# A bilinear-interaction kernel: cores take 1,024 rows and 60 pairs in place of 512 rows and all 120

## The diff under test

The 4,096 samples are divided over four groups of two cores, and the 120 pairs over the two cores of a group: a core takes 1,024 samples and 60 pairs. It still loads all 16 fields, each now 1 MB, into five slots that are used again, and the fields come in blocks of four (`B`, `A`, `C`, `D`) that set the order of the pairs. A pair has four blocks of output, each 128 embedding numbers by 512 samples, six matmuls and one PSUM bank; the fourth block of a pair stands behind the first matmuls of the next. A bank is multiplied alone (512 columns), the two blocks of a half get the bias in one operation of 1,024 columns and go out in one store of 512 KB. ScalarE makes the high part of weights and fields, and GpSimd the low part of both, but for the first pairs and the first field. There are 8 warm-up matmuls of 512 columns in place of 19 of 256. The new file also has code that forms a pair from seven products in place of eight; the table that turns it on (`SEVEN_FROM`) is empty, so `FAST` is false for every pair and none of it runs.

```diff
 P = 128
 BATCH, FIELDS, EMBED = 4096, 16, 256
-ROWS = BATCH // CORES
-HALVES = EMBED // P
...
+BATCH_GROUPS, PAIR_GROUPS = 4, 2
+ROWS = BATCH // BATCH_GROUPS
+COLS = ROWS // 2
...
+B, A, C, D = (range(4 * n, 4 * n + 4) for n in range(4))
+BLOCKS_OF_FIELDS = [(0, 1, 3, 2), (1, 3, 2, 0)]
+LOCAL = [[4 * block + n for block in blocks for n in range(4)] for blocks in BLOCKS_OF_FIELDS]
+PAIRS = [(B[i], B[j]) for i in range(4) for j in range(i + 1, 4)]
+PAIRS += [(tail, head) for head in [*A, *C[:2]] for tail in B]
+PAIRS += [(B[i], C[k]) for i, k in [(0, 2), (0, 3), (3, 2), (1, 2), (1, 3), (3, 3), (2, 2), (2, 3)]]
+PAIRS += [(tail, head) for tail in D for head in C]
+PAIRS += [(C[i], C[j]) for i in range(4) for j in range(i + 1, 4)]
+N = len(PAIRS)
+LAST = N - 1
...
+HALF = [0, 0, 1, 1]
+PART = [1, 0, 0, 1]
...
+X_AT = {(0, 1): X12, (0, 0): X11, (1, 0): X21, (1, 1): X22}
+W_BLOCKS, SEVEN = 4, 7
...
+C12, C11, C21, C22 = range(4)
+FIRST_BLOCKS, BLOCKS = (C11, C21, C12, C22), (C11, C12, C21, C22)
+SEVEN_FROM = {}
...
+SPLIT_BASE = {**{B[n]: 7 * n for n in range(4)}, **{D[n]: 7 * n for n in range(4)},
+              **{C[n]: 7 * n for n in range(3)}}
+SPLIT_BLOCKS = 25
+BEFORE = {**{D[n]: B[n] for n in range(4)}, **{C[n]: D[n] for n in range(3)}}
+FIRST_USE = {field: min(n for n, pair in enumerate(PAIRS) if field in pair) for field in range(FIELDS)}
...
+RAW_SLOTS, SPLIT_SLOTS, X_SLOTS = 6, 4, 5
...
+VECTOR_PAIRS = 2
+SUM_LEAD, HI_LEAD, LOAD_LEAD = 3, 2, 7
+X_SLOT = dict(zip([*B, *A, *C, *D], [0, 1, 2, 3, 4, 0, 1, 3, 2, 4, 0, 1, 3, 3, 3, 3]))
+X_SUMS = {}
+X_HI = {1: [(B[1], X11), (B[1], X21)], 2: [(B[1], X12), (B[1], X22)],
+        3: [(B[2], X11), (B[2], X21)], 4: [(B[2], X12), (B[2], X22)],
+        7: [(B[3], X11), (B[3], X21)], 8: [(B[3], X12), (B[3], X22)],
+        34: [(D[0], X11)], 35: [(D[0], X21), (D[0], X12)], 36: [(D[0], X22)],
+        40: [(D[1], X11), (D[1], X21)], 41: [(D[1], X12), (D[1], X22)],
+        44: [(D[2], X11), (D[2], X21)], 45: [(D[2], X12), (D[2], X22)],
+        46: [(C[0], X11), (C[0], X21)], 47: [(C[0], X12), (C[0], X22)],
+        48: [(D[3], X11), (D[3], X21)], 49: [(D[3], X12), (D[3], X22)],
+        51: [(C[1], X11), (C[1], X21)], 52: [(C[1], X12), (C[1], X22)],
+        53: [(C[2], X11), (C[2], X21)], 54: [(C[2], X12), (C[2], X22)]}
+X_LO_VECTOR = {}
+X_LO_GPSIMD = {n: [x for x in blocks if x not in X_LO_VECTOR.get(n, [])] for n, blocks in X_HI.items()}
...
+X_LOADS = {5: [A[1]], 10: [A[2]], 13: [A[3]], 17: [C[0]], 20: [C[1]], 24: [C[2]], 27: [C[3]], 30: [D[0]],
+           38: [D[1]], 42: [D[2]], 46: [D[3]]}
+CHUNK_ENDS = [0, COLS // 2, COLS * 3 // 4, COLS]
+CHUNKS = [slice(a, b) for a, b in zip(CHUNK_ENDS, CHUNK_ENDS[1:])]
...
+    return [(n - 1, C22)] * (n > 0) + [(n, block) for block in blocks[:-1]]
...
+def biased_beside(n):
+    made = [(n - 2, 0)] if n > 1 and FAST[n - 2] else []
+    made += [(n - 1, 1)] if n > 0 else []
+    return made + ([] if FAST[n] else [(n, 0)])
...
+def bank_tenants():
+    free_at, last = [0] * 8, [None] * 8
+    bank, previous = {}, {}
+    step = 0
+    ends = {}
+    def enter(n, what, until):
+        b = min(range(8), key=lambda i: free_at[i])
+        bank[n, what], previous[n, what] = b, last[b]
+        free_at[b], last[b] = until, (n, what)
...
+            for place, block in enumerate(block_order(n)[:-1] if n == LAST else block_order(n)):
+                enter(n, block, step + 2 * place + 5)
+            step += 8
...
+        x_raw = sb("x_raw", [P, X_SLOTS, 4, COLS], F32)
+        x_hi = sb("x_hi", [P, SPLIT_BLOCKS, COLS], F32R)
+        x_lo = sb("x_lo", [P, SPLIT_BLOCKS, COLS], F32R)
+        result = sb("result", [P, RESULT_SLOTS, 2, COLS], F32)
...
-        xw = ctx.enter_context(nc.psum_tensor("xw", [P, PSUM_SLOTS, HALVES, ROWS], F32))
...
+        xw = ctx.enter_context(nc.psum_tensor("xw", [P, 8, COLS], F32))
...
+        def wait_bank(engine, n, what):
+            if PREVIOUS[n, what] is None:
+                return
+            before, was = PREVIOUS[n, what]
+            if was == "corner":
+                engine.wait_ge(corner_copied, FAST_INDEX[before] + 1)
+            else:
+                engine.wait_ge(multiplied, MULTIPLIED_AT[before, was])
...
+            def load_duo(duo):
+                n = 2 * duo
+                if n >= RAW_SLOTS:
+                    wait_w_lo(sp, n + 1 - RAW_SLOTS)
+                at = n % RAW_SLOTS * 8 + 4
...
+                slot = X_SLOT[field]
+                earlier = [f for f in range(field) if X_SLOT[f] == slot]
+                if earlier:
+                    gone = earlier[-1]
+                    heads = [n for n, (_, head) in enumerate(PAIRS) if head == gone]
+                    if heads:
+                        sp.wait_ge(multiplied, max(MULTIPLIED_AT[heads[-1], what] for what in range(4)
+                                                   if (heads[-1], what) in MULTIPLIED_AT))
...
+                sp.dma_start(x_raw[:, slot], x[field - 1]).then_inc(x_loaded[field], 16)
...
+            def store(n, half):
+                sp.wait_ge(biased, BIASED.index((n, half)) + 1)
+                slot = result_slot(n, half)
+                sp.dma_start(out[n, half], result[:, slot]).then_inc(stored[slot], 16)
+            for k in range(2):
+                sp.dma_start(x_raw[:, 0, RAW_OF[FIRST_X[k]]], x_first[k]).then_inc(first_x_loaded[k], 16)
+            for k in range(2, 4):
+                sp.dma_start(x_raw[:, 0, RAW_OF[FIRST_X[k]]], x_first[k]).then_inc(first_x_loaded[k], 16)
+            sp.dma_start(w_raw[:, 8:12], w_second).then_inc(second_w_loaded, 16)
+            load_field(B[1])
+            load_duo(1)
             sp.dma_start(bias_sb[:], bias).then_inc(bias_loaded, 16)
...
+            load_field(B[2])
+            load_duo(2)
+            load_field(B[3])
+            load_field(A[0])
+            for n in range(N):
+                if n % 2 == 0 and n + RAW_SLOTS < N:
+                    load_duo((n + RAW_SLOTS) // 2)
+                for field in X_LOADS.get(n, []):
+                    load_field(field)
+                for made in biased_beside(n):
+                    store(*made)
+            slot = result_slot(LAST, 1)
+            sp.wait_ge(biased, len(BIASED) + 1)
+            sp.dma_start(out[LAST, 1, :, 0], result_block(LAST, C21)).then_inc(stored[slot], 16)
             for c in range(len(CHUNKS) - 1):
-                sp.wait_ge(chunk_biased, c + 1)
-                store(len(UNITS) + c)
...
+            for c in range(len(CHUNKS) - 1):
+                add_bias(LAST, 1, 4 + c)
             act.wait_ge(last_chunk_biased, 1)
...
+            def multiply(n, what):
+                if not FAST[n]:
+                    place = block_order(n).index(what) if what < 4 else what - 1
+                    dve.wait_ge(block_summed, 4 * PLAIN_INDEX[n] + place + 1)
...
+                head = PAIRS[n][1]
+                if n == FIRST_USE[head]:
+                    dve.wait_ge(x_loaded[head], 16)
+                if what == C11 or what == C21 and not FAST[n]:
+                    wait_result_slot(dve, n, HALF[what])
+                nc.vector.tensor_tensor(result_block(n, what), bank(n, what),
+                                        x_raw[:, X_SLOT[head], min(what, 3), columns(n, what)], ALU.mult
+                                        ).then_inc(multiplied, 1)
+            for k in range(2):
+                make_first_w(k)
+                make_x_lo(B[0], FIRST_X[k])
+            for m in FIRST_X[2:]:
+                make_x_lo(B[0], m)
+            make_first_w(2)
+            for n in range(N):
+                blocks, late = block_order(n), n > 0 and FAST[n - 1]
+                if FAST[n]:
...
+                    if n > 0:
+                        multiply(n - 1, C22)
+                    for what in blocks[:-1]:
+                        multiply(n, what)
+                for field, m in X_SUMS.get(n, []):
+                    sum_x(field, m)
+                for field, m in X_LO_VECTOR.get(n, []):
+                    make_x_lo(field, m)
...
+                if VECTOR_PAIRS <= n + HI_LEAD < N:
+                    make_w_lo(n + HI_LEAD)
+                for field, m in X_LO_GPSIMD.get(n, []):
+                    make_x_lo(field, m)
...
-            for _ in range(WARM_UP):
-                nc.tensor.matmul(xw[:, PSUM_SLOTS - 1, 0, 0:WARM_COLUMNS], ones[:, 0:P], ones,
-                                 start=True, stop=True)
...
+            def plain_block(n, what):
+                tail, place = PAIRS[n][0], min(what, 3)
+                wait_bank(pe, n, what)
+                for k in range(2):
+                    m = X_AT[k, PART[place]]
+                    wait_x(tail, m)
+                    done = product(bank(n, what), n, W_OF[HALF[place], k], tail, m, k == 0, k == 1,
+                                   columns(n, what))
+                done.then_inc(block_summed, 1)
...
+            for b in range(8):
```

(144 more changed lines are left out.)

564 lines of the change are left out of this document (318 added, 246 removed).

## What the kernel has to compute

```
# emb (4096, 16, 256), weight (120, 256, 256), bias (120, 256), all float32
row_idx, col_idx = np.triu_indices(16, k=1)
p = emb_inputs[:, row_idx]
q = emb_inputs[:, col_idx]
out = jnp.einsum('bpe,pef->bpf', p, weight) * q + bias   # (4096, 120, 256)
```

## The kernel as it stood

| | before |
|---|---|
| device time, median of 3 | 340.63 us |
| span of the profiled execution (slowest core) | 339.3 us |
| PE busy | 331.6 us (98%) |
| DVE, ACT, POOL busy | 212.9, 166.7, 147.6 us |
| chain of waits, PE's share | 96% |
| HBM read, written by the core | 39.97 MB, 62.91 MB |
| granted TensorE clock, all cores | 0.996 to 1.000 |

### Profiler output for the unedited kernel

One profiled execution on the slowest core, in us unless ns is written; L12 is line 12 of the kernel. 1 busy time (PEld: TensorE's weight loads), 2 busy tenths in 40 slices (PEclk: granted clock), 3 DMA queues, 4 the chain that ended last, 5 costly groups with the idle time before them and its releaser, 6 DMA issues.

```text
span 339.3 us, 4704 instructions; the slowest of 8 cores (337.5 to 339.3 us)
## 1 busy us (share of the span) xinstructions
PE 331.6 (98%) x1471; PEld 273.4 (81%) x1471; DVE 212.9 (63%) x226; ACT 166.7 (49%) x251; POOL 147.6 (43%) x64
## 2 busy tenths in 40 slices
PE   6999999999999999999999999999999999999995
PEld 4788888888888888888888888888888888888884
DVE  2978766566585555556565555556576776768853
ACT  3176454544444455544445555444445554544553
POOL 0145445454444525344453535344344645365420
PEclk9999999999999999999999999999999999999999
DMA  6999999999999999999999999999999999998485
GB/s 173 298 327 338 298 344 295 354 275 357 301 329 328 311 327 321 326 321 319 313 323 299 349 312 333 322 317 329 328 297 327 283 316 277 294 283 303 178 258 178
DMA packets 30408, 103.19 MB, mean 304 GB/s; under 512 B 3376, under 2 KB 4144, under 8 KB 30384
## 3 DMA queue, kind: packets, MB, share of 16 engines
q1 hardware_dynamic: 29952, 102.57, 95.9%
q10 hardware_dynamic: 432, 0.33, 0.5%
HBM read 39.97 MB, written 62.91 MB: 303 GB/s over the span
## 4 chain that ended last, share of the span: by engine, by line
PE 96%; DMA 2%; DVE 1%; SPq 0%; issue 0%; DVEq 0%
PE xw L316 96%; DMA w_raw<-w_head 2%; SPq L190 0%; DVE w_lo L229 0%; DVE x_lo L234 0%; DVE w_hi L223 0%; DVE result L288 0%; DVE result L293 0%; DVEq L292 0%; DVEq L291 0%; DVEq L287 0%; DVEq L286 0%; DVEq L226 0%; DVEq L217 0%
## 5 line engine op out<-in xcount | busy, mean ns | idle before, releaser
L400 ACT ACTIVATE result<-result,bias_sb 128x512 f32<-128x512 f32 x239 | 160.2, 717 | 159.9 <-DVE result L265 156.2
L302 POOL TENSOR_TENSOR w_lo<-w_raw,w_hi 128x1024 fp32r<-128x1024 f32 (+1 forms) x60 | 147.4, 2456 | 176.5 <-DVE w_hi L223 176.5
L265 DVE TENSOR_TENSOR result<-xw,x_raw 128x1024 f32<-128x1024 f32 (+1 forms) x125 | 146.9, 1177 | 113.5 <-PE xw L316 107.2
L316 PE MATMUL xw<-x_hi,w_hi 128*128 128x512 f32 (+1 forms) x484 | 184.9, 388 | 2.0 <-DVE w_hi L223 1.1
L316 PE MATMUL xw<-x_hi,w_lo 128*128 128x512 f32 (+1 forms) x484 | 185.0, 388 | 0.4 <-DVE w_lo L229 0.4
L316 PE MATMUL xw<-x_lo,w_hi 128*128 128x512 f32 (+1 forms) x484 | 184.9, 388 | 0.0
L316 PEld LDWEIGHTS xw<-x_hi,w_hi 128*128 128x128 f32 x484 | 90.7, 188 | 21.3 <-issue 2.6
L316 PEld LDWEIGHTS xw<-x_hi,w_lo 128*128 128x128 f32 x484 | 90.8, 188 | 19.6 <-issue 1.1
L316 PEld LDWEIGHTS xw<-x_lo,w_hi 128*128 128x128 f32 x484 | 90.8, 188 | 18.8 <-issue 0.3
L223 DVE CAST w_hi<-w_raw 128x1024 fp32r<-128x1024 f32 (+2 forms) x65 | 43.1, 663 | 6.4 <-DMA w_raw<-w_first 6.4
L247 DVE TENSOR_TENSOR x_lo<-x_raw,x_hi 128x1024 fp32r<-128x1024 f32 x14 | 17.8, 1270 | 2.0 <-ACT x_hi L378 1.8
(11 more groups left out here) (5 smaller groups left out, 0.6 us busy)
## 6 DMA issues: line engine op xcount, KB each, us to landing
out<-result SPq DMA_DIRECT2D x114, 512.0 KB, 14.1
w_raw<-weight SPq DMA_DIRECT2D x56, 512.0 KB, 14.2
x_raw<-x SPq DMA_DIRECT2D x15, 512.0 KB, 15.0
out<-result SPq DMA_DIRECT2D x11, 256.0 KB, 3.7
w_raw<-w_head SPq DMA_DIRECT2D x7, 256.0 KB, 9.1
x_raw<-x_first SPq DMA_DIRECT2D x2, 256.0 KB, 4.4
w_raw<-w_first ACTq DMA_DIRECT2D x2, 128.0 KB, 5.0
out<-result SPq DMA_DIRECT2D x1, 128.0 KB, 3.2
```

The source lines that it names most:

```text
L265: nc.vector.tensor_tensor(result[:, u % RESULT_SLOTS, halves, rows], xw[:, u % PSUM_SLOTS, halves, rows], x_raw[:, j, halves, rows], ALU.m ...
L302: nc.gpsimd.tensor_tensor(w_lo[:, split, k], w_raw[:, raw, k], w_hi[:, split, k].bitcast(F32), ALU.subtract).then_inc(w_split, 1)
L316: done = nc.tensor.matmul(xw[:, u % PSUM_SLOTS, half, rows], w[:, n % WEIGHT_SLOTS, k, f], xs[:, row, k, rows], start=start and t == 0, st ...
L400: added = nc.scalar.activation(result[:, u % RESULT_SLOTS, half, rows], result[:, u % RESULT_SLOTS, half, rows], ACT_IDENTITY, bias=bias_s ...
```

## A guess before measuring

TensorE was taken to bound the kernel with unchanged work of 325 us; only the ends, first pair and last store, would add: 340.6 + 0.4 = 341.0 us, range 339.4 to 344.5.

## Timing with the edit

The edit hardly moved the run time (+0.34%).

The changed kernel takes 341.74 us (median of 7 runs, 341.34 to 342.59) against 340.63 us: a ratio of 1.0034, 95% interval 1.0021 to 1.0048, or 1.1 us. A second measurement gave 341.73 against 340.51 us (1.0031, 1.0018 to 1.0044). So it is slightly slower, at the edge of 0.3%.

What follows compares the result with a forecast made beforehand.

Steps and rivals of the forecast that it cites:

- the sum of 0.4 us: Whole kernel: the ends, first pair and tail, add 0.4 us to 340.6 us; within 0.3% had chance 0.50.
- TensorE's work is the same, one matmul each 226 ns: Middle of the kernel: the same 1,440 matmuls of 512 columns, 325 us, without a gap at full clock.
- Waiting on a PSUM bank after six matmuls costs nothing: TensorE: bank waits after six matmuls instead of twelve cost nothing, as the last units before already waited so.
- The lighter traffic and the other engines are off the path: Traffic falls from 103 to 96 MB; VectorE's multiplies take 165 us, ScalarE about 205; none reaches 325 us.
- The slow side that was named: 1 MB fields ahead of small weights, ScalarE waiting in order: 344 us or more; slower by over 0.3% 0.38.
- the 3 us allowed: Slow case of late fields and ScalarE in program order: 344 us or more, beside the forecast 341.0 us.
- The fast side: Head: lighter traffic brings first operands earlier, saving 1.5 us of waits, ending at 339.1 us; faster by over 0.3% 0.12.
- Up to 0.5 us in the first pair, because 0.5 MB of field has to arrive: Head: after its first 12 matmuls the kernel needs 0.5 MB of field, where a 256 KB matrix was enough.
- 0 to 0.5 us at the tail for the 512 KB store: After the last matmul: the last large store is 512 KB instead of 256, adding 0 to 0.5 us.

## Looking back

### Why the prediction was right in its sum and wrong in where the time went

The forecast was 341.0 us, 339.4 to 344.5, most likely within 0.3%; measured were 341.74 us, 1.1 us or 0.33% more than before, and 341.73 us in a second measurement of the same kernel (340.51 before). That the sum of 0.4 us came within 0.7 us of the outcome is in good part luck: most of what was lost stood in none of its terms.

**The main cause.** The part with the largest effect that an edit shows is a fetch of instructions. The changed kernel waits on TensorE 345 times instead of 218, and those waits are instructions. A thirteenth 16 KB piece of TensorE's instructions is therefore fetched at the very end. In some executions it falls, on one core, into the last microsecond of stores; the packet takes about 1 us, the rest of the stores then comes one packet at a time, and that core ended 0.6 to 1.7 us after the mean of its neighbours (four cores in six traces). The kernel's time is that of its slowest core. With 118 more waits of TensorE and nothing else changed, the fetch came at 323 to 327 us, and the kernel took 340.87 us instead of 341.73 (0.86 us by medians, 0.5 by the ratios to the kernel before), while the mean core stayed at 338.9 us. A core over 340 us was then in 1 of 11 executions; without the waits it was in 9 of 18, in the kernel before in 8 of 85. Added to a kernel with two other edits, the earlier high parts and the smaller last stores named below, the same waits gave 0.76 us. The Trainium skill, Runtime: NRT & Kernel Launch, section "Instruction fetch mechanics", says that a sequencer refills in blocks of 16 KiB by its own DMA queue and that the cost is mostly hidden. The traces agree with the size; a block that meets the last stores was not hidden.

**Two other parts.** They move all cores, and the fetch does not explain them: the mean core was 1.0 us later than before in the first measurement (339.4 against 338.4) and 0.6 us in the second. In the first, the one of 341.74 us, they are all that is seen: the slowest core was 0.6 us behind the mean, no more than before, and its one trace has no fetch among the last stores. There TensorE was 0.65 us late by its 25th matmul, most of it on two cores at the lower clock level, and 1.16 us by its 97th, the rest being operands of a field that came late. The first did not come back in the second measurement's trace (the 25th matmul at 13.01 us against 13.13 before); the second did, with 0.3 us on average. Two high parts made one pair earlier and stores of single blocks (256 KB) in the last three pairs, on top of the added waits, brought the mean core from 338.9 to 338.6 us. With the added waits as well as both of these the kernel took 340.72 us against 340.51: no difference that can be measured.

**TensorE's work is the same, one matmul each 226 ns: right.** 443 starts in 100 us before and after.

**Waiting on a PSUM bank after six matmuls costs nothing: this step missed.** No wait for a bank stopped TensorE, and in that sense it held. But it looked at the wait and not at its instruction. The lengthened stream cost 0.5 to 0.9 us on the slowest core in the second measurement.

**The lighter traffic and the other engines are off the path: right for the middle, wrong for one place.** ScalarE was forecast at about 205 us busy and took 193, VectorE's multiplies took the 165 forecast. The slow side that was named, a 1 MB field ahead of what is small and ScalarE in program order, did occur, at 25 to 27 us: six of eight cores lost 0.2 to 1.0 us. It cost far less than the 3 us allowed. Making two high parts one pair earlier removed every gap, and TensorE ended 0.05 us before the kernel before. The fast side, first operands that land earlier because there is less traffic, did not occur: the seventh matmul started at 8.8 and 8.3 us in the two traces of the changed kernel, at 8.2 before.

**Up to 0.5 us in the first pair, because 0.5 MB of field has to arrive: not shown.** The head was 0.65 us late in one trace and not late in the other. What the first pair had was a slow clock: with the shorter warm-up, two to five cores in nearly every trace ran 6 to 16 of their first matmuls 0.42 us apart. Mostly that hid in the waits for loads of the first pair. Only in the first measurement's trace did it reach past the twelfth matmul, on two cores, and these two were the slowest. With the new warm-up alone the kernel before took 340.72 us against 340.67, and a second trace of the changed kernel had no such core at the same time of 341.73 us. So it is no standing part of the loss that these runs could show. The prediction did not speak of the warm-up at all.

**0 to 0.5 us at the tail for the 512 KB store: agrees in size, shown weakly.** With 256 KB stores in the last three pairs, beside the earlier high parts, the last store landed after 2.31 us instead of 2.85, and the mean core went from 338.8 to 338.5 us. But with 512 KB stores it also landed after 2.36 us in one trace, and with 256 KB after 2.53 in another. It didn't shorten the median (341.3 and 341.5), since the late core set it.

The terms don't add up to the sum, as each shifts the mean or the slowest of eight cores. Left open: what the first measurement of 341.74 us owed to the fetch, whether the slow first matmuls cost time in executions without a trace, why the fetch comes early on one core and not on its neighbours, whose TensorE runs the same stream, and whether the kernel before can be slowed by its stream alone (with 108 added waits 340.85 against 340.51 us, interval 0.9995 to 1.0021).

### What to carry to other kernels

When a kernel on eight cores changes by a few tenths of a per cent, look at the spans of all cores in all executions: a mean that is back in place beside a slowest core that isn't says that something rare hits one core. Count instructions as well as work when waits get finer, and look at which instruction fetches fall into the last stores; satisfied waits can move them. In a fixed program order, make operands that are already loaded ahead of operations that wait for a later load: two high parts moved by one pair removed the gap on every core.

### What was not expected of the hardware

A single 16 KB instruction packet took 0.96 us, and the 24 packets of 1,024 and 512 bytes that were left of the last stores then went out one at a time, at 8 to 23 GB/s, as from one engine; with such a packet among the last stores a 64 KB store took 3.5 to 4.0 us instead of 2.0 to 2.9. The same program on eight cores fetched its last piece of instructions at 337.8 us on one core and after 339 us on most others. And on two cores TensorE ran at its lower level up to 12.4 and 13.7 us, while the granted clock of the profile's rows read 1.00 on one of them.
